# An mLSTM cell in two 128-token chunks, with a state carried from the first to the second

### Which function is being tuned?

```python
log_f = jax.nn.log_sigmoid(fg)
cs = jnp.cumsum(log_f, axis=1)
fg_mat = cs[:, :, None] - cs[:, None, :]
log_fg_mat = jnp.where(mask, fg_mat, -jnp.inf)          # causal, 256 x 256
log_D = log_fg_mat + ig[:, None, :]
max_log_D = jnp.max(log_D, axis=-1, keepdims=True)
D_mat = jnp.exp(log_D - max_log_D)
qk = jnp.einsum('hsd,htd->hst', qh, kh) / np.sqrt(DH)
C = qk * D_mat
normalizer = jnp.maximum(jnp.abs(C.sum(axis=-1, keepdims=True)), jnp.exp(-max_log_D))
h = jnp.einsum('hst,htd->hsd', C / (normalizer + EPS), vh)
...
att = softmax(jnp.einsum('bthd,btgd->bthg', q, k) / np.sqrt(HD))   # 16 x 16 for each token
combined = jnp.einsum('btd,edf,bte->btf', h2, We, gate)
```

### What was edited?

The causal half of the second token block against the first, a 128x128 score block for each head, is no longer formed: a state (the keys of the first chunk, weighted, times its values; 33 columns for each head) is computed once for each sequence, and the queries of the second chunk are multiplied by it. The exponent is built whole in TensorE (a product over 27 rows, and the mask), in four blocks of 512 columns, each with both diagonal 128x128 blocks of two heads, so that one exponential serves two heads. The scores are plain F32 products over 32 rows, taken directly from the transposed q and k; part_hi and part_lo are gone. The slots M0 to M8 become M_state, M_exp0, M_qk0, M_exp1, M_qk1, M_out0 and M_out1. GpSimd gets the weighting of the keys and the addition of the state's part, after the last of the cell's evictions. All steps are written out, the loop is gone. Cutting the experts' weights moves ahead of the steps; cutting the other weights comes after M_out1 of step 0 on ScalarE. The biases are laid out by their loads (16 partitions) instead of in one row.

```diff
...
-SLOTS = ["A_cell", "B_scores", "M0", "B_max", "X0", "A_x1", "B_shift", "M1", "X1", "B_split", "A_rms",
-         "B_values", "A_norm", "M2", "X2", "A_turn", "X3", "M3", "X4", "A_down", "B_o", "A_q", "X5",
-         "A_kv", "B_turn_o", "M4", "B_wo", "X6", "M5", "X7", "B_rms", "M6", "B_turn_h2", "M7", "B_gate",
-         "M8", "B_logits"]
+SLOTS = ["A_cell", "B_scores", "M_state", "M_exp0", "B_max", "X0", "A_x1", "B_shift", "M_qk0", "X1", "B_split", "A_rms",
+         "B_values", "A_norm", "M_exp1", "X2", "A_turn", "X3", "M_qk1", "X4", "A_down", "B_o", "A_q", "X5",
+         "A_kv", "B_turn_o", "M_out0", "B_wo", "X6", "M_out1", "X7", "B_rms", "B_turn_h2", "B_gate",
+         "B_logits"]
...
-            run(0, True, False, False, False)
-            run(1, True, True, False, False)
-            run(2, True, True, True, False)
-            run(3, True, True, True, True)
-            with eng.Fori(4, B - 1) as s:
-                run(s, True, True, True, True)
-            run(B - 1, True, True, True, True)
-            run(B, False, True, True, True)
-            run(B + 1, False, False, True, True)
-            run(B + 2, False, False, False, True)
+            for s in range(B + 3):
+                run(s, s < B, 1 <= s <= B, 2 <= s <= B + 1, 3 <= s)
...
 ...
-                            wait(pool, d_ready, NH * s)
-                            apart(pool)
-                            pool.tensor_copy(a_b[:, :, :], a_t[:, :, bass.ds(s, NH, B)]).then_inc(a_ready, 1)
+                            wait(pool, cell_done, s)
+                            pool.tensor_copy(wg_b[:, :, :], wg_t[:, :, s::B]).then_inc(wg_ready, 1)
+                            pool.wait_ge(wg_ready, s + 1)
+                            pool.wait_ge(vload, 16 * NJ * (s + 1))
+                            wait(pool, state_done, s)
+                            pool.tensor_tensor(kw[:, :, :], vals[:, 0, :, 0:DH],
+                                               wg_b[:, 0, :].unsqueeze(2).to_broadcast([P, NH, DH]), ALU.mult)\
+                                .then_inc(kw_ready, 1)
                         if at(s, 0):
-                            for c in range(NC):
-                                pool.wait_ge(e_hi_ready, c + 1)
-                                ins = pool.tensor_tensor(we_lo[:, c, :],
-                                                         we_raw[:, c, :, :].rearrange("p e n -> p (e n)"),
-                                                         f32(we_hi[:, c, :]), ALU.subtract)
-                            ins.then_inc(e_lo_ready, 1)
                             split_weights()
...
+                    if slot == "M_out1" and m:
+                        pool.wait_ge(o_evict, 2 * (s + 1))
+                        pool.tensor_tensor(off_v, off_v, wg_b[:, 1, :].unsqueeze(2).to_broadcast([P, NH, VW]), ALU.mult)\
+                            .then_inc(off_scaled, 1)
+                        pool.wait_ge(off_scaled, s + 1)
+                        pool.tensor_tensor(hm[:, 1, :, :], hm[:, 1, :, :], off_v, ALU.add).then_inc(cell_done, 1)
...
-            def part_hi(b, h):
-                wait(act, s_ready, NH * (b - 1) + h + 1)
-                cols, c = bass.ds(b * S, S), h * DH // P
-                src, hi_lo, lo_hi, _ = blocks(h)
-                for dst, rows in ((k_parts, src), (k_parts, hi_lo), (q_parts, src), (q_parts, lo_hi)):
-                    ins = act.activation(dst[rows, h, :], (ct_all if dst is k_parts else qt_all)[src, c, cols],
-                                         ACT.Copy)
-                ins.then_inc(qk_hi, 1)
...
-                    if slot[0] == "M" and m:
-                        h = int(slot[1:])
-                        if h in (NH // 2 + 1, NH):
-                            k = 0 if h < NH else 1
-                            act.wait_ge(pv_done, NH * s + (k + 1) * NH // 2)
-                            wait(act, hm_read, s)
-                            act.activation(hm[:, :, k * NH // 2:(k + 1) * NH // 2, :],
-                                           bank_o[:, 0:NJ * NH // 2 * VW]
-                                           .rearrange("p (j h e) -> p j h e", j=NJ, h=NH // 2), ACT.Copy)\
-                               .then_inc(o_evict, 1)
-                        if h < NH:
-                            act.wait_ge(mb_ready, NH * s + h + 1)
-                            wait(act, c_ready, NH * s + h - 1)
-                            if h == 0:
-                                act.wait_ge(a_ready, s + 1)
-                            act.activation(decay[:, h % 2, 0:S], bank_m[:, 0:S], ACT.Exp,
-                                           bias=a_b[:, 0, h:h + 1], scale=-1.0)
-                            act.activation(decay[:, h % 2, S:TRI], bank_m[:, S:TRI], ACT.Exp,
-                                           bias=a_b[:, 1, h:h + 1], scale=-1.0).then_inc(d_ready, 1)
-                        if at(s, 0) and h in (1, 2):
-                            split_experts(h - 1)
-                        if at(s, 0) and h == 4:
-                            split_weights()
-                        if 0 < h < NH and not at(s, B - 1):
-                            part_hi(s + 1, h - 1)
-                        if h == 0 and not at(s, 0):
-                            part_hi(s, NH - 1)
+                    if slot in ("M_exp0", "M_exp1") and m:
+                        p = int(slot[-1])
+                        for i in range(2):
+                            hh = 2 * p + i
+                            act.wait_ge(mb_ready, HH * s + hh + 1)
+                            wait(act, c_ready, HH * (s - 1) + hh + 1)
+                            act.activation(decay[:, hh, :], bank_pair[i][:, :], ACT.Exp, scale=-1.0).then_inc(d_ready, 1)
+                    if slot in ("M_out0", "M_out1") and m:
+                        p = int(slot[-1])
+                        act.wait_ge(pv_done, 2 * s + p + 1)
+                        wait(act, hm_read, s)
+                        wait(act, cell_done, s)
+                        half = bank_o[:, 0:6 * 2 * VW].rearrange("p (k c x) -> p k c x", k=3, c=NC)
+                        act.activation(hm_v[:, :, :, 2 * p:2 * p + 2, :].rearrange("p j c k e -> p j c (k e)"),
+                                       half[:, 0:2], ACT.Copy)
+                        act.activation(off[:, :, 2 * p:2 * p + 2, :].rearrange("p c k e -> p c (k e)"),
+                                       half[:, 2], ACT.Copy).then_inc(o_evict, 1)
+                    if at(s, 0) and slot == "M_out1":
+                        split_weights()
...
-                    if slot[0] == "M" and m and int(slot[1:]) < NH:
-                        h = int(slot[1:])
-                        dve.wait_ge(s_ready, NH * s + h + 1)
-                        dve.wait_ge(d_ready, NH * s + h + 1)
-                        wait(dve, pv_done, NH * s + h - 1)
-                        dve.scalar_tensor_tensor(out=cell[:, h % 2, :], in0=bank_s[:, 0:TRI], scalar=QSCALE,
-                                                 in1=decay[:, h % 2, :], op0=ALU.mult, op1=ALU.mult)\
-                           .then_inc(c_ready, 1)
+                    if slot == "M_state" and m:
+                        dve.wait_ge(state_done, s + 1)
                         if at(s, 0):
-                            split_biases(h)
-                    if slot[0] == "M" and m:
-                        h = int(slot[1:])
-                        if 2 <= h < NH and not at(s, B - 1):
-                            part_lo(s + 1, h - 2)
-                        if h < 2 and not at(s, 0):
-                            part_lo(s, NH - 2 + h)
+                            dve.wait_ge(consts, 1)
+                        wait(dve, pv_done, 2 * s)
+                        dve.tensor_tensor(state[:, :, :, :].rearrange("p c k e -> p c (k e)"),
+                                          bank_o[:, 0:NC * HH * VW].rearrange("p (c x) -> p c x", c=NC),
+                                          block_mask[:, :, :].rearrange("p k e -> p (k e)").unsqueeze(1)
+                                          .to_broadcast([P, NC, HH * VW]), ALU.mult).then_inc(state_ready, 1)
+                    if slot in ("M_qk0", "M_qk1") and m:
+                        p = int(slot[-1])
+                        dve.wait_ge(s_ready, NPAIR * s + p + 1)
+                        dve.wait_ge(d_ready, HH * s + 2 * p + 2)
+                        wait(dve, pv_done, 2 * (s - 1) + p + 1)
+                        for i in range(2):
+                            hh = 2 * p + i
+                            dve.scalar_tensor_tensor(out=cell[:, hh, :], in0=bank_pair[i][:, :], scalar=QSCALE,
+                                                     in1=decay[:, hh, :], op0=ALU.mult, op1=ALU.mult)\
+                               .then_inc(c_ready, 1)
+                        if at(s, 0) and p == 1:
+                            split_biases()
...
-                    if slot[0] == "M" and m:
-                        h = int(slot[1:])
```

(154 more changed lines are left out.)

164 lines of the change are left out of this document (65 added, 99 removed).

### Where does the old version spend its time?

The page is one execution under the profiler, slowest core; times in us unless marked ns, Lnnn a source line. Parts: engine busy times, 40 slices in busy tenths (PEclk is TensorE's granted clock), DMA queues, the critical chain, the costliest instruction groups (busy, mean ns, idle before and its releaser), DMA issues.

```text
span 514.2 us, 9842 instructions
## 1 busy us (share of the span) xinstructions
PE 422.2 (82%) x3400; PEld 328.1 (64%) x3400; DVE 337.3 (66%) x761; ACT 253.3 (49%) x588; POOL 121.1 (24%) x181
## 2 busy tenths in 40 slices
PE   1881358479699799989998998999899989858667
PEld 1550246357587688677777876787788677647555
DVE  3756778864546686777787778786885745632455
ACT  1237897438366755575485558555742422221010
POOL 7320076550020420132041204110430222040010
PEclk9996555555558577968896899698778968977789
DMA  6732100204422803370363217133702441270200
GB/s 202 261 99 49 33 0 3 39 1 107 39 44 84 82 11 59 86 79 23 55 106 49 42 59 107 20 64 88 76 23 43 100 46 24 84 83 4 42 20 21
DMA packets 141263, 31.60 MB, mean 61 GB/s; under 512 B 123414, under 2 KB 139034, under 8 KB 141227
## 3 DMA queue, kind: packets, MB, share of 16 engines
q1 hardware_dynamic: 138682, 28.92, 31.6%
q10 hardware_dynamic: 2544, 2.23, 1.3%
HBM read 20.28 MB, written 10.72 MB: 60 GB/s over the span
## 4 chain that ended last, share of the span: by engine, by line
PE 58%; DMA 10%; ACT 10%; issue 8%; DVE 8%; SPq 3%; POOL 1%; DVEq 0%; ACTq 0%; POOLq 0%
PE w L1129 7%; PE w L1130 6%; PE w L1131 6%; PE bank_x L1129 6%; PE bank_x L1131 5%; PE bank_x L1130 5%; DMA q_grp<-q_dram 3%; DMA kv_all<-in_x 3%; SPq L473 2%; ACT k_parts L698 2%; DMA kv_dram<-kv_nat 2%; PE w L1293 2%; ACT q_parts L698 2%; PE bank_o L1267 2%; PE bank_m L1239 2%
## 5 line engine op out<-in xcount | busy, mean ns | idle before, releaser
L1114 DVE SCALAR_TENSOR_TENSOR work<-bank_x,gate,work 128x256 f32<-128x256 f32 x128 | 61.6, 481 | 32.1 <-PE bank_x L1131 29.1
L1129 PE MATMUL bank_x<-we_hi,h_hi 128*128 128x512 f32 x128 | 62.7, 490 | 0.0
L1130 PE MATMUL bank_x<-we_lo,h_hi 128*128 128x512 f32 x128 | 56.9, 445 | 0.0
L1131 PE MATMUL bank_x<-we_hi,h_lo 128*128 128x512 f32 x128 | 56.3, 440 | 0.0
L1035 DVE SCALAR_TENSOR_TENSOR cell<-bank_s,decay 128x384 f32<-128x384 f32 x64 | 35.6, 556 | 30.3 <-PE bank_s L1251 18.0
L698 ACT ACTIVATE q_parts<-qt_all 32x256 fp32r<-32x256 f32 (+1 forms) x128 | 53.0, 414 | 1.5
L698 ACT ACTIVATE k_parts<-ct_all 32x256 fp32r<-32x256 f32 (+1 forms) x128 | 52.8, 412 | 1.9
L632 POOL TENSOR_TENSOR gpw<-gmv 128x2 f32<-128x2 f32 x8 | 1.6, 196 | 176.2 <-issue 133.9
L786 ACT ACTIVATE decay<-bank_m,a_b 128x256 f32<-128x256 f32 x64 | 30.2, 472 | 24.0 <-PE bank_m L1244 23.4
L942 DVE TENSOR_TENSOR k_parts<-ct_all,k_parts 32x256 fp32r<-32x256 f32 x64 | 34.9, 545 | 4.4 <-ACT q_parts L698 2.5
L1249 PE MATMUL bank_s<-q_parts,k_parts 128*128 128x256 f32 x64 | 29.1, 455 | 9.6 <-DVE cell L1035 9.5
(11 more groups left out here) (232 smaller groups left out, 1192.9 us busy)
## 6 DMA issues: line engine op xcount, KB each, us to landing
kv_dram<-kv_nat SPq DMA_DIRECT2D x8, 512.0 KB, 2.8
kv_all<-kv_dram SPq DMA_DIRECT2D x64, 64.0 KB, 3.4
kv_all<-in_x SPq DMA_DIRECT2D x2, 1024.0 KB, 11.0
work<-in_L_ffn_We ACTq DMA_DIRECT2D x2, 1024.0 KB, 15.0
vals<-in_ctx SPq DMA_DIRECT2D x16, 128.0 KB, 3.0
work<-in_x SPq DMA_DIRECT2D x8, 256.0 KB, 2.7
q_dram<-q_nat SPq DMA_DIRECT2D x8, 256.0 KB, 2.1
q_grp<-q_dram SPq DMA_DIRECT2D x8, 256.0 KB, 5.8
```

The lines of the kernel that those rows point to most:

```text
L1114: dve.scalar_tensor_tensor(out=acc[:, j, :], in0=bank_x[k % 2][:, u * D:(u + 1) * D], scalar=gate[:, j, ex:ex + 1], in1=(base if ex == 0 e ...
L1129: pe.matmul(dst, a_hi, b_hi, start=start, stop=False, skip_group_check=True)
L1130: pe.matmul(dst, a_hi, b_lo, start=False, stop=False, skip_group_check=True)
L1131: return pe.matmul(dst, a_lo, b_hi, start=False, stop=stop, skip_group_check=True)
```

### How long did it take before?

| | |
|---|---|
| median of 3 runs | 517.14 us (514.78 to 518.21) |
| span of the profiled execution | 514.2 us |
| TensorE matmul busy | 422.2 us (82%) |
| VectorE busy | 337.3 us (66%) |
| ScalarE busy | 253.3 us (49%) |
| GpSimd busy | 121.1 us (24%) |
| chain that ended last | TensorE 58%, DMA 10%, ScalarE 10%, issue 8%, VectorE 8% |

### What happened to the run time?

Change in run time: +5.4%.

The kernel became slower: 544.13 us (543.53 to 544.33) against 515.96 us for the kernel before, run beside it; ratio 1.054, 95% interval 1.049 to 1.059. The profiled execution spans 541.8 us against 514.2.

What follows compares the result with a forecast made beforehand. The prediction took a chain of waits through ScalarE and VectorE, besides a TensorE busy for about 45 of 47 us, to bound full steps; 4 us saved in each of 7 steps, 28 us, gave 488 us, between 466 and 506.

Steps and rivals of the forecast that it cites:

- The relief of ScalarE and VectorE: In each full step, removed copies and subtractions take about 8 us off the chain; half comes through, 4 us in 7 steps.
- modelled overlap: In a full step, TensorE's busy time of about 45 of 47 us was taken to be partly modelled overlap.
- TensorE gains little: On TensorE, old scores of 5.7 us a step become 5.4 us, less if products on different rows overlap.
- The trip through memory: Ahead of the attention scores, the round trip stays, has some 2 to 3 us to spare and becomes the next limit.
- Step 0: ScalarE's bound on the cell (28.9 of 33.2 us) shrinks, but weight cuts delay GpSimd's last additions; no gain counted.
- The way to a slower time: F32 products on the chain, not overlapping, at half clock, plus 10 us in step 0: about 525 us; 0.08 slower by over 1%.

### Why was the prediction wrong?

The main cause of the slower time (544.1 us instead of 516.0): the change gave GpSimd work that its in-order list put on the chain of a step. In step 4 GpSimd scaled and added the state's part first and took up the attention branch's rms 3.8 us after its input was ready, where the kernel before took it up after 0.1 us. With that order on GpSimd alone reversed, the kernel took 528.2 us instead of 544.1. With TensorE's state product (the first chunk's weighted keys times its values) also moved to a later place, away from its wait for GpSimd's weighted keys, and ScalarE's cutting of the weights ahead of step 0, it took 515.8 us against 515.4 for the kernel before (ratio 0.9965 to 1.0047).

Point by point:

- The relief of ScalarE and VectorE was priced at 8 us a step on the chain, half of it to come through, 28 us in all. This step failed. The relief itself came (128 us of ScalarE's busy time, 81 us of VectorE's), but with the three placements mended step 4 took 47.4 us, as before, and the seven steps 325.6 us instead of 328.5. The 8 us had been read as a sum of pieces of one chain. Each piece had a rival just behind it. In the part up to the attention scores it was the trip of keys, values and queries through memory: that part became 1.8 us shorter and was then limited by the trip. In the part from the scores to the next step it was TensorE's own products, which filled 18.94 of 19.08 us in the kernel before. In all, TensorE stood idle for only 2.3 of the 47.5 us of step 4 before the change, by its busy times, which the prediction named and set aside as in part modelled overlap. A gain of 4 us a step had to come out of TensorE's own time too, where the prediction expected little.
- That TensorE gains little was right, and the scores were even cheaper than priced: 0.34 us each, 5.4 a step, against 2.2 us a step on the chain, because they overlap in pairs. That is no gain, though: on the chain the old scores took 0.23 us a head at 2.4 GHz, 1.8 a step. And the sum left out where the other products would stand. The state and the two exponents (1.08, 1.92 and 1.93 us on the chain of step 4) stand behind the two rows of small products of the attention (96 products of 16 columns each), and all three ran at 1.2 GHz there. In the same two places the kernel before had one head's exponent (0.77 us, also at 1.2 GHz) and one head's products (1.36 us at 2.4 GHz).
- The trip through memory was expected to be the next limit, with 2 to 3 us to spare. The mechanism was right: with the placements mended it is on the chain. In the change as made GpSimd's order came first.
- GpSimd was not priced in a full step at all, and this omission turned the sign. Its addition ahead of the rms is the larger part (15.9 of the 28.2 us). The weighted keys, which wait for the one buffer of values, cost TensorE no wait in steps 2 to 7 of the change as made; once the addition was out of the way, they cost it 6.8 us there.
- Step 0 was expected to gain nothing, since the weight cuts stand behind the last eviction. The cuts were seen but set at nothing in the sum: the transposes that mark step 1 came 9.4 us later, and moving ScalarE's cut ahead of the steps brought them 7.9 us earlier; by itself that kernel took 539.6 us.
- The way to a slower time that was named, F32 products that do not overlap at the half clock and 10 us in step 0, had the second half right (9.4 us) and the first wrong: the products overlap, and in step 4 they ran at 2.4 GHz.

A rival was TensorE's idle stretch in the tail of the step, as the cause through its clock: with 18 products put into that stretch, whose results are not used, the kernel took 540.7 us, not told apart from 544.1. That leaves the clock elsewhere in the step open. With all three placements mended, the part behind the attention scores was 1.7 us longer than before at a granted clock of 0.66 instead of 0.77. The kernel with the first two placements alone, whose steps are the same from step 1 on, took 44.7 us instead of 47.4 for step 4 in its profile, at a clock of 0.89 instead of 0.82. How much of the expected gain the clock took, and how much TensorE's added products, no run tells apart.

Left open, too: what the move of the state product is worth alone (523.7 us with it and the new order, 528.2 with the order, intervals of the ratio 1.012 to 1.028 and 1.013 to 1.028), and whether the exponents, placed elsewhere, would let the change be faster than the kernel before; that was not tried.

### What carries over to other kernels?

Before counting what a change removes, list the operations that it adds to each in-order engine, and ask of each one what already stood behind it in that engine's list and when that one's input is ready. A few short operations on a nearly idle engine can hold a whole step if they wait for something late. And a busy engine that is relieved gives little where the next limit of that stretch, here the trip through memory and TensorE itself, ends at almost the same time: first look how long the busiest engine stands idle in the step (here 2.3 of 47.5 us).

### What did the runs show of the hardware?

- Plain F32 products over 32 rows, on different row strips and into different banks, start 0.01 us apart. A slot of 8 (listed as 16 instructions) took 1.1 us at 2.4 GHz in step 4 and 2.1 us at 1.2 GHz in step 0, though in step 4 each instruction shows as 0.27 to 0.37 us.
- Filling TensorE's idle 3.4 us in step 4 put off the fall of its clock from 25.6 to 29.4 us into the step, so that the gate's products took 0.12 us instead of 0.21. In the row of 96 products of 16 columns that came next, and behind it, the granted clock was 0.50 with the filler and without it.
- Such a row took about the same time at either clock: in step 4 of the kernel before, 3.1 us at a granted clock of 0.50 and 3.3 us at 1.00.
- In both kernels, ahead of the first A_turn, VectorE took 7.0 us for the first of two equal operations (the second took 0.4 us in the changed kernel) while GpSimd zeroed the keys' buffer for 6.9 us. No run moved the zeroing, so that it was the cause is not shown; it is the same in both kernels and no part of the loss.
